# Zero rows written ahead, added rows by table, partial sums on VectorE, and new orders at the stage entries

### What is the reference?

```python
h = concat([cls, patches @ W.T + b]) + pos_enc          # 64 x 37 x 256
h = h + attn0(layernorm(h))                             # 16 heads, relative bias, causal
x = layernorm(h)
shared = down(silu(gate(x)) * up(x))                    # 704 wide
scores, idx = top_k(softmax(x @ wr.T + rb), 2)          # of 7 experts
h = h + shared + sum(w_e * expert_e(x))                 # only 2 of the 7 have weight
h = h + attn1(layernorm(h))                             # causal
x = layernorm(h)
h = h + down1(silu(gate1(x)) * up1(x))                  # 768 wide
```

### What was edited?

- Zeros go to all 18,240 routed rows in nine transfers right after the loads of the first weights; the first scatter waits for them. The seven fills after routing, and the copy of the regions' ends, are gone.
- The embedding's added rows become a table on VectorE (`add_t`), added when a group is read out of PSUM; the extra matmuls and ScalarE's read-out are gone, and the loops are unrolled.
- Attention two begins with the first routed sum and the first norm's two large steps on VectorE instead of GpSimd; the third routed sum moves ahead of the mask products; 22 matmuls whose results nobody reads stand on TensorE before the first routed rows.
- In both attentions the second score product stands behind the first two value transposes.
- In the second feed-forward VectorE adds the two halves of channels first, so mean and variance are one matmul each.
- At the experts' entry half of the first tile's weights is prepared before the scatters have landed, the first tile's rows go ahead of the second half, and six such matmuls go ahead. In the feed-forwards the add of the last group's output stands half a step earlier.

```diff
-            for k in range(SPARE):
-                r = EXPERTS * REGION + k * P
-                sp.dma_start(xs[r:r + P, :], zero_x[:]).then_inc(s_pad, 16)
+            for r in range(0, ROWS, FILL * P):
+                rows = min(FILL, (ROWS - r) // P)
+                sp.dma_start(xs[r:r + rows * P, :].rearrange("(p k) d -> p k d", p=P),
+                             zero_x[:].unsqueeze(1).to_broadcast([P, rows, XW])).then_inc(s_pad, 16)
...
-            sp.wait_ge(s_ends, 1)
-            for e in range(EXPERTS):
-                row = sp.value_load(ends[0:1, e:e + 1], min_val=0, max_val=ROWS - P)
-                sp.dma_start(xs[bass.ds(row, P), :], zero_x[:]).then_inc(s_pad, 16)
...
                 if l == 1:
-                    sum_routed(0, 0, 0)
+                    pool.wait_ge(C.sum, 1)
                     sum_routed(1, 1, 0)
...
+                else:
+                    pool.wait_ge(a.xl, 1)
+                    sum_routed(2, 0, 1)
                 km(a, 0, 0)
                 km(a, 0, 1)
                 norm(a, 1, 1)
...
-                if l == 1:
-                    sum_routed(2, 0, 1)
...
                 upper_weights(0, w, 0)
+                rows_idle(act)
                 upper_weights(0, w, 1)
...
                 if l == 1:
+                    dve.wait_ge(s_gat[0], 32)
+                    dve.tensor_tensor(yg[0][:, :, 0], yg[0][:, :, 0], yg[0][:, :, 1], ALU.add).then_inc(C.sum, 1)
                     add_routed(0, 0, 6)
                     add_routed(0, 1, 7)
                 centre(a, 0, 6)
...
+                    dve.wait_ge(a.rsd, FREE + 1)
+                    dve.tensor_tensor(xn[0][:], cen[:], rsd[:].unsqueeze(1).to_broadcast([P, DK, N]),
+                                      ALU.mult).then_inc(a.xn, 1)
                     add_routed(1, 0, 2)
                     add_routed(1, 1, 3)
+                    dve.wait_ge(a.xh, 1)
+                    dve.tensor_tensor(xa[0][1], xn[0][:], xa[0][0].bitcast(F32), ALU.subtract).then_inc(a.xl, 1)
...
+            def halves_of_h(g):
+
+                dve.wait_ge(F[1].mean_mm, g)
+                dve.tensor_tensor(hsum, h[:, 0, group(g)], h[:, 1, group(g)], ALU.add).then_inc(s_sums, 1)
...
                 lower_weights(0, w, 0)
+                rows_idle(dve)
+                tile_in(0, 0)
                 lower_weights(0, w, 1)
-                tile_in(0, 0)
...
+            def embedding_out(g, b):
+
+                dve.wait_ge(emb_mm, FREE + g + 1)
+                by_image = lambda t: t.rearrange("p c (i t) -> p c i t", t=T)
+                dve.tensor_tensor(by_image(h[:, :, group(g)]), by_image(ps[:, 2 * b:2 * b + 2, 0:N]),
+                                  add_t.unsqueeze(2).to_broadcast([P, DK, GI, T]), ALU.add).then_inc(emb_cp, 1)
...
                 for m in range(DK):
-                    add_rows(m, 2 * b + m)
                     for k in range(PK):
...
+            def summed(of, at, done, bk):
+                pe.wait_ge(s_sums, at)
+                mm(ps[:, bk, 0:N], mean_w, of).then_inc(done, 1)
...
+            def keep_going(times):
+
+                for _ in range(times):
+                    mm(ps[:, 0, 0:2 * P], ident, cst[:, 0:2 * P])
...
                 if l == 1:
+                    keep_going(22)
                     routed_out(0, 0, 0, 6)
                     routed_out(0, 0, 1, 7)
                     pe.wait_ge(C.h, 2)
                 mean(a, 0, 6)
+                if l == 0:
+                    embed(GROUPS - 2, 0)
+                variance(a, 0, 7)
                 if l == 1:
                     routed_out(1, 1, 0, 2)
                     routed_out(1, 1, 1, 3)
-                if l == 0:
-                    embed(GROUPS - 2, 0)
-                variance(a, 0, 7)
...
-                scores(1, 0, 0, 1)
...
                     at("V0", values, n, g, 0)
                     at("V1", values, n + 1, g, 1)
+                    if X.first:
+                        scores(1, 0, 0, 1)
+                        probs_t(n, 0)
...
-                            mean(s, g + 2, 6)
+                                mean(s, g + 2, 6)
+                            else:
+                                summed(hsum, 2 * g + 1, s.mean_mm, 6)
...
+                keep_going(6)
                 tile_in(0, 0, 0)
```

More of the change, by code:

```diff
@@ L49 @@
 ROWS = EXPERTS * REGION + SPARE * P
+FILL = 16
+FILLS = -(-ROWS // (FILL * P))
 NOWHERE = 2 * TOKENS
@@ L53 @@
 ALL = slice(None)
-MEAN_AT, VARIANCE_AT = (2, 0), (4, 2)
+MEAN_AT, VARIANCE_AT = (2, 0), (4, 3)
 LAG = 2
@@ L62, in hidden_chunks, with vit_kernel @@
     return [min(P, width - a) for a in range(0, width, P)]
-def vit_kernel(nc, xT, onehot, embW, embAdd, consts, qkv0, qkvb0, wo0, wob0, bias0, qkv1, wo1, wob1,
+def vit_kernel(nc, xT, embW, embAdd, consts, qkv0, qkvb0, wo0, wob0, bias0, qkv1, wo1, wob1,
                gu0, dn0, ew, rT, rb, gu1, dn1, xs, ys, out):
@@ L115, in vit_kernel @@
         both = embedding_at = used[0]
-        emb_a = carve("emb_a", D, rows=ADDED)
-        one_s = carve("one_s", N, rows=ADDED)
+        emb_a, add_t = carve("emb_a", DK, ADDED), carve("add_t", DK, T)
         x_in = carve("x_in", 2, PK, N)
-        emb_p, add_p = halves("emb_p", PK, D), halves("add_p", D, rows=ADDED)
-        one_r = carve("one_r", N, rows=ADDED, dt=F32R)
+        emb_p = halves("emb_p", PK, D)
         x_p = [halves(f"x_p{b}", PK, N) for b in range(2)]
@@ L159, in vit_kernel @@
         VT = vts[:, 0:DK * 2 * N].rearrange("p (c i a k) -> p c i a k", c=DK, i=GI, a=2)
+        vb_at = -(-nc.sbuf_base // 32) * 32
         Vb = [sb(f"Vb{b}", [W2, 2, D]) for b in range(2)]
+        hsum = nc.alloc_sbuf_tensor_at("hsum", [P, N], F32, offset=vb_at)[:]
+        assert nc.sbuf_base - vb_at >= 4 * N
         tile_w = [[nc.alloc_sbuf_tensor_at(f"tile_w{half}{part}", [P, 2 * DK, IH], F32R,
@@ L203, in vit_kernel @@
         tile_to = [sb(f"tile_to{b}", [P, 1], U32) for b in range(2)]
-        ends = sb("ends", [1, EXPERTS], I32)
         zero_x = sb("zero_x", [P, XW])
@@ L216, in vit_kernel @@
         s_token, s_pad, s_table, s_t = sem("s_token"), sem("s_pad"), sem("s_table"), sem("s_t")
-        s_ends = sem("s_ends")
         s_deq = sem("s_deq")
@@ L224, in vit_kernel @@
         s_gat = [sem("s_gat0"), sem("s_gat1")]
-        s_zero, s_tab = sem("s_zero"), sem("s_tab")
+        s_zero, s_sums = sem("s_zero"), sem("s_sums")
         emb_mm, emb_cp = sem("emb_mm"), sem("emb_cp")
@@ L268, in norms_idle, with rows_idle @@
             eng.wait_ge(F[0].hd, FREE + len(hidden_chunks(I0)) * GROUPS)
+            eng.wait_ge(s_table, 1)
+            eng.wait_ge(s_exw, 16 * EARLY)
+        def rows_idle(eng):
             for scattered in s_scat:
                 eng.wait_ge(scattered, 64 * GROUPS)
-            eng.wait_ge(s_table, 1)
-            eng.wait_ge(s_exw, 16 * EARLY)
         def over_tiles(eng, step):
@@ L314, in _ @@
             sp.dma_start(emb_a, embAdd).then_inc(s_embw, 16)
-            sp.dma_start(one_s, onehot).then_inc(s_embw, 16)
             for chunks, done in zip(PK_HALVES, (s_embw, s_embw2)):
@@ L342, in _ @@
             load_experts(range(beside))
-            sp.wait_ge(s_ends, 1)
-            for e in range(EXPERTS):
-                row = sp.value_load(ends[0:1, e:e + 1], min_val=0, max_val=ROWS - P)
-                sp.dma_start(xs[bass.ds(row, P), :], zero_x[:]).then_inc(s_pad, 16)
             for scattered in s_scat:
                 sp.wait_ge(scattered, 64 * GROUPS)
-            sp.wait_ge(s_pad, 16 * (EXPERTS + SPARE))
             sp.wait_ge(s_table, 1)
@@ L425, in attention @@
                     pool.sem_inc(buf_free, FREE)
-                norm(a, 0, 0)
-                lower_x(a, 0, 0, xa[0])
+                if l == 0:
+                    norm(a, 0, 0)
+                    lower_x(a, 0, 0, xa[0])
+                else:
+                    pool.wait_ge(a.xl, 1)
+                    sum_routed(2, 0, 1)
                 km(a, 0, 0)
@@ L484, in scatter @@
             def scatter(s, g, b, between):
+                if g == 0:
+                    pool.wait_ge(s_pad, 16 * FILLS)
                 pool.wait_ge(s_token, 2 * g + 1)
@@ L550, in _ @@
                     pool.affine_select(out=tab, in_=tab, compare_op=ALU.is_ge, fill=-BIG, base=0,
-                                       pattern=[[0, HEADS], [-1, T]], channel_multiplier=1).then_inc(s_tab, 1)
+                                       pattern=[[0, HEADS], [-1, T]], channel_multiplier=1).then_inc(s_zero, 1)
             pool.wait_ge(s_cst, 16)
-            pool.wait_ge(s_tab, 4)
+            pool.wait_ge(s_zero, 9)
             pool.tensor_copy(token_of[:].rearrange("p a k -> p (a k)"), token2[0:W2]).then_inc(s_token, 1)
@@ L574, in _ @@
                 act.dma_start(bias[0][q:q + T], bias0).then_inc(s_bias, 16)
-            def embedding_out(g, b):
-                act.wait_ge(emb_mm, FREE + g + 1)
-                act.activation(h[:, :, group(g)], ps[:, 2 * b:2 * b + 2, 0:N], ACT.Copy).then_inc(emb_cp, 1)
```

(90 more changed lines are left out.)

### What did one profiled run look like?

One profiled execution on the slowest core, in us unless ns is written; L12 is line 12 of the kernel. 1 busy time (PEld: TensorE's weight loads), 2 busy tenths in 40 slices (PEclk: granted clock), 3 DMA queues, 4 the chain that ended last, 5 costly groups with the idle time before them and its releaser, 6 DMA issues.

```text
span 1073.9 us, 28079 instructions
## 1 busy us (share of the span) xinstructions
PE 988.6 (92%) x10628; PEld 893.7 (83%) x10629; DVE 624.9 (58%) x1184; ACT 628.5 (59%) x1087; POOL 379.3 (35%) x298
## 2 busy tenths in 40 slices
PE   5988999988999986999999999994699999899998
PEld 5876888868999975999999999993578888699997
DVE  3326667766566654667667667661266776534343
ACT  3436677865556544666666665651376678565652
POOL 1135444465777760111111111113554644621210
PEclk9989999998999998999999999996699999999999
DMA  6630000007211135111111111105211100000000
GB/s 228 221 111 2 3 3 3 3 2 321 65 32 36 37 71 226 34 39 33 35 39 34 35 39 32 37 35 152 50 35 26 26 2 4 2 13 12 24 23 23
DMA packets 31028, 57.70 MB, mean 54 GB/s; under 512 B 13084, under 2 KB 22506, under 8 KB 29780
## 3 DMA queue, kind: packets, MB, share of 16 engines
q1 hardware_dynamic: 15800, 38.55, 11.4%
q0 software_dynamic: 13328, 10.66, 3.7%
q10 hardware_dynamic: 1804, 7.11, 1.7%
HBM read 41.51 MB, written 14.67 MB: 52 GB/s over the span
## 4 chain that ended last, share of the span: by engine, by line
PE 77%; POOL 6%; issue 5%; DVE 4%; ACT 4%; DMA 4%; SPq 0%; DVEq 0%; ACTq 0%; POOLq 0%
PE ps L1279 24%; PE ps L1284 15%; PE ps L1286 14%; PE ps L1285 14%; POOL routed_in L501 3%; PE ps L1678 3%; PE ps L1430 2%; PE ps L1419 2%; PE ps L1661 1%; DMA routed_in<-prs,slot 1%; ACT RTs L675 1%; ACT RTs L673 1%; DMA arena<-in_ew_dram 1%; DMA x_in<-in_xT_dram 1%; PE ps L1296 1%
## 5 line engine op out<-in xcount | busy, mean ns | idle before, releaser
L1193 DVE TENSOR_TENSOR tile_w<-arena,tile_w 128x1408 fp32r<-128x1408 f32 x86 | 139.4, 1622 | 78.1 <-ACT tile_w L839 78.1
L525 POOL DMA_INDIRECT routed_out<-yt,tile_to x43 | 41.1, 956 | 295.8 <-DVE yt L1215 295.8
L1284 PE MATMUL ps<-tile_w,xTs 128*128 128x352 f32 x344 | 119.2, 346 | 4.9 <-DVE xTs L1198 4.9
L839 ACT ACTIVATE tile_w<-arena 128x1408 fp32r x86 | 118.3, 1376 | 4.9 <-issue 4.7
L1279 PE MATMUL ps<-arena,shared 128*128 x516 | 118.7, 380 | 1.0 <-ACT shared L833 1.0
L1285 PE MATMUL ps<-tile_w,xTs 128*128 128x352 f32 x344 | 111.8, 325 | 0.0
L1286 PE MATMUL ps<-tile_w,xTs 128*128 128x352 f32 x344 | 111.7, 325 | 0.0
L826 ACT ACTIVATE shared<-ps 128x352 f32<-128x352 f32 x86 | 39.6, 461 | 112.7 <-PE ps L1286 112.7
L1279 PEld LDWEIGHTS ps<-arena,shared 128*128 128x128 f32 x516 | 94.7, 190 | 12.5 <-issue 1.3
L399 POOL TENSOR_TENSOR Km<-KT,cst 128x592 f32<-128x592 f32 x64 | 75.6, 1183 | 79.2 <-PE ps L1279 44.5
L1094 DVE TENSOR_TENSOR Hd<-Sg,ps 128x296 f32<-128x296 f32 x96 | 44.3, 462 | 74.4 <-ACT Sg L792 70.1
(11 more groups left out here) (196 smaller groups left out, 2820.4 us busy)
## 6 DMA issues: line engine op xcount, KB each, us to landing
arena<-in_ew_dram SPq DMA_DIRECT2D x5, 2176.0 KB
x_in<-in_xT_dram SPq DMA_DIRECT2D x7, 888.0 KB, 5.2
xt<-routed_in SPq DMA_DIRECT2D x43, 129.0 KB
arena<-in_ew_dram ACTq DMA_DIRECT2D x2, 2176.0 KB, 10.5
yg<-routed_out SPq DMA_DIRECT2D x8, 512.0 KB
out_dram<-h SPq DMA_DIRECT2D x8, 296.0 KB, 2.7
routed_in<-zero_x SPq DMA_DIRECT2D x13, 129.0 KB
qkv_w<-in_qkv_dram ACTq DMA_DIRECT2D x2, 768.0 KB, 9.7
```

What stands on the lines that cost most here:

```text
L839: act.activation(tile_w[half][0], gate_up_of(w, half), ACT.Copy).then_inc(s.wh, 1)
L1193: dve.tensor_tensor(tile_w[half][1], gate_up_of(w, half), tile_w[half][0].bitcast(F32), ALU.subtract).then_inc(s.wl, 1)
L1284: pe.matmul(out_, w[1], x[0], start=start, stop=False)
```

### How long did it take before?

| what | value |
|---|---|
| measured time, median of 3 | 1074.16 us (1073.86 to 1074.87) |
| the profiled execution's own time | 1075.73 us |
| its span | 1073.9 us |
| TensorE busy | 988.6 us, 92% |
| VectorE, ScalarE busy | 624.9 us, 628.5 us |
| GpSimd busy | 379.3 us |
| HBM written | 14.67 MB |
| TensorE in the chain that ended last | 77% |

### What did the forecast say?

TensorE, 92% busy, was taken to bound nearly the whole kernel, with waits at stage entries. Terms of 8 + 2 + 4 + 7.5 + 6 = 27.5 us, less a little for VectorE's added work, gave 1047.5 us, range 1038 to 1058.

### Faster or slower?

New time over old: 0.9961, so close to no change.

The changed kernel takes 1069.88 us (median of 5 runs, 1067.98 to 1074.73), the kernel before 1074.16 us (1073.86 to 1074.87). The ratio is 0.9961, 95% interval 0.9942 to 0.9979: 4.3 us faster, where 27 were forecast. The profiled execution took 1067.98 us, the shortest of the five, with a span of 1066.1 us; the one of the kernel before took 1075.73 us, with a span of 1073.9 us. So the traces lie 7.8 us apart where the medians lie 4.3 apart.

The account below looks back on a forecast made before the run.

Parts of the forecast that it names:

- the strongest way to the other side: Attention one: nine fills writing some 19 MB slow loads and instruction fetch, entries gain nothing: 1080 us; slower given 0.04.
- Entry of the experts: Experts' entry: last scatter's 6.13 us landing loses its seven fills, half the first weights prepared under it: 4 us.
- Second feed-forward: Second feed-forward: twelve means of 1.00 us each are halved on a busy TensorE: 6 us.
- Embedding: Embedding: fourteen pairs of 39-row matmuls leave TensorE's path: about 7 us, 8 if the restarts go too.
- Entry of attention two: Attention two's entry: first sum and norm steps on VectorE 2.5 us, third sum 2, filler matmuls 3.
- The step about the 22 filler matmuls: Attention two's entry: fillers return at most 4.5 us of clock loss, but end before routed rows land; 3 counted.
- Reordered scores in attention one: Both attentions: value transposes ahead of the second scores fill most of the 2.57 us gap: 2 to 3 us together.

### Why was the prediction wrong?

The forecast was 27 us faster; the change brought 4.3 us (1074.16 to 1069.88 us). Its direction was right, its size was not.

**The main cause is the nine early zero fills.** They write 18.8 MB in place of 1.7 MB and hold the DMA engines over 90% busy from about 40 to 131 us. Beside them attention one lost 15.7 us between its second and its fifth centring. With the thirteen small fills put back and all else of the change kept, the kernel took 1055.22 us, 0.9824 of the time before (0.978 to 0.9868), and those 15.7 us were gone; with the nine fills as the only change the old kernel took 1092.36 us, 1.0157 of its time (1.011 to 1.0203; 18.8 us by the medians of 1092.36 and 1073.56). The prediction named this as the strongest way to the other side, instruction fetch included, put only a small chance on it, and entered no cost for it in the sum. That is the step that failed: nothing waits for the fills before routing, but they moved 246 GB/s through slices in which the kernel before had moved 111, 2 and 3, and other work was late beside them. With the fills put back the 1055.22 us lie 7.7 us over the forecast of 1047.5, inside its range of 1038 to 1058; the smaller misses are below.

**How the traffic reaches TensorE.** In attention one TensorE pauses for 1.0 to 3.1 us inside runs of matmuls that have no semaphore between them: six pauses with 10.9 us in all between 84 and 133 us, each ending 1.4 to 1.6 us after a 16 KB packet of the instruction queue has landed. With the small fills back these six are gone, with eight such packets in 55 us against seven. The remaining 5 us or so, an estimate from 9% of 55 us, go with a granted clock of 0.88 in place of 0.97 in that stretch. The Trainium skill, "Runtime: NRT & Kernel Launch", section "Instruction fetch mechanics", says that an engine's sequencer fetches its code by its own DMA queue in 16 KiB blocks, and that this is mostly hidden. The packets' size agrees; "mostly hidden" holds in the traces with idle DMA engines and not in those with full ones, where the measurement decides. A packet itself takes 1.0 to 1.2 us beside the traffic and 0.9 to 1.4 us without it, so what the traffic lengthens is the time before the packet. That the pauses are refills is read from this timing; no run took the refills away. Traffic of the same kind elsewhere cost time as well, each time through another transfer: nine transfers of the same size beside the first feed-forward lengthened the scatters' landing from 4.5 to about 10 us and cost 6.8 us there, with no more waits at issue; transfers of 1.3 MB beside each step of the experts' loop, with the DMA engines busy 68% of the time, lengthened the load of a tile's rows to 6.3 us and a tile from 7.36 to about 9.4 us, while nearly all of the engines' instructions kept their durations. So in these runs busy DMA engines delayed the small transfers, and each stage paid for the one that it waits for.

**Entry of the experts, 4 us forecast, 0.9 us measured.** The prediction charged part of the last scatter's 6.13 us to the seven fills beside it. Without them it still took 5.29 us in the changed kernel and 6.04 us in the old one, where taking them out gained 0.2 us at this entry. With them in place the new order gained 1.6 and 0.8 us in two traces, and the scatter took 6.36 and 5.52 us. The fills' coincidence in time with the scatter was read as a cause.

**Second feed-forward, 6 us forecast, 2.6 us measured.** TensorE's side was right: a mean fell from 1.00 to 0.50 us. On VectorE's side the prediction took off under 1 us for all of its added work, and left out that the new sum of the two halves falls beside GpSimd's subtraction: it takes 1.71 us, where an addition of the same size just before takes 0.46, and delays the gated product behind it, so a group fell only from 16.96 to 16.84 us. With the mean back as two matmuls and only the variance's partial sum kept, a group took 16.4 us. The Trainium skill, "SBUF — State Buffer", section "Who interferes with whom", says that a VectorE instruction with two SBUF inputs contends with a GpSimd instruction that reads SBUF, and calls the shared port pair an exclusive lock. The trace agrees: all six sums begin beside a GpSimd subtraction and end 0.3 us after it. No run moved the sum away from the subtraction, so its 1.71 us are not shown apart.

**Embedding, 8 us forecast, 10.8 us measured.** Removing the two extra matmuls was worth a little more than was said: a group came every 4.9 us in place of 6.25, 0.68 less for each half group, where the 8 us of the forecast are 0.57 for each of fourteen. The last two groups, which ran at a clock of 0.57 between 60 and 72 us, ran at 0.90 afterwards (53 to 70 us); that was not in the sum, and as far as the forecast goes it is luck. Five more traces of the same code stand 8.5 to 10.5 us ahead at this point.

**Entry of attention two, 8.5 us forecast with its share of the reordering, 9.5 us measured in the profiled run.** VectorE's routed sum took 1.23 us in place of 2.34, as forecast. The step about the 22 filler matmuls was wrong: they were taken to end before the rows had landed, but each is two instructions in the trace, they last 9.73 us, from 738.03 on, and end at 747.8, behind the landing at 746.6. TensorE then paused for 0.15 us, and the clock held. In six profiled runs with the fillers it held in two, after pauses of 0.15 and 0.46 us; in the four in which the rows landed later and the pause was 0.66 to 1.71 us it fell (to 0.64 and 0.55 in one), and the entry gained only 5.3 to 6.2 us. So the gain that was forecast for the fillers came in some executions only; no run leaves them out, so their worth is read from these differences. That the 9.5 us lie so near the forecast is in part luck.

**Reordered scores in attention one, 1 us or more forecast.** The gap fell from 2.57 to 1.25 us, but with the small fills back the lead grew by 0.3 us only from the second centring to the third, the stretch with the gap in it. Where the other 1 us went was not traced.

### What carries over to other kernels?

A transfer that nobody waits for is still not free: work out its bytes over the bandwidth of the stretch, and look at what else passes through the DMA engines there, refills of straight-line code, as it seems here, included. Moving a step to an engine with a low busy share is priced by the instruction beside which it lands, and a coincidence in time with a long transfer is tested by removing one of the two before it is counted as a gain.

### What was not expected of the hardware?

- Issuing nine transfers of 2 MB in a row from a compute engine held that engine for 75.91 us; the changed kernel's nine held SyncE for 73.51 us, and no compute engine.
- Where TensorE issues about 39 instructions a microsecond (1,071 matmuls and 1,069 weight loads in 55 us, with eight instruction packets), it paused beside the DMA traffic with nothing to wait for; where it issues about 15 (773 and 773 in 105 us without the traffic, 721 and 720 beside it) it showed no added wait at issue. That the rate is the reason is not shown.
- The same instructions ahead of the same wait kept TensorE's clock at full in two profiled runs and lost it in four, with 3 to 4 us between them, as the routed rows landed 9.6 to 11.1 us after the last tile. The changed kernel's own times spread over 6.8 us; those of the kernel before spread over 1 us beside them, and over 8.6 in a later set of seven.
